# Keys of 16 of 25 node tiles made in the first graph layer's first five slots instead of in the projection

### What is the reference?

```python
def _L0_gnn_ref(feat, src, dst, ...):
    q = (feat @ Wq.T + bq).reshape(n, H, D)
    k = (feat @ Wk.T + bk).reshape(n, H, D)
    v = (feat @ Wv.T + bv).reshape(n, H, D)
    e = jnp.einsum('ehd,ehd->eh', q[src], k[dst]) * scale
    m = jax.ops.segment_max(e, dst, num_segments=n)
    ex = jnp.exp(e - m[dst])
    sa = ex / jax.ops.segment_sum(ex, dst, num_segments=n)[dst]
    rst = jax.ops.segment_sum(sa[:, :, None] * v[src], dst, num_segments=n).reshape(n, H * D)
    skip = feat @ Wskip.T + bskip
    g = sigmoid(concatenate([skip, rst, skip - rst], -1) @ Wgate.T + bgate)
    rst = layernorm(g * skip + (1 - g) * rst) * ln_w + ln_b
    return jnp.where(rst >= 0, rst, prelu_a * rst)

def _L1_gnn_ref(feat, eweight, W, b, src, dst):
    agg = jax.ops.segment_sum(feat[src] * eweight, dst, num_segments=n)
    h_neigh = agg / jnp.maximum(degree, 1.0)[:, None]
    return jnp.concatenate([h_neigh, feat], axis=-1) @ W.T + b

h = jnp.maximum(_layernorm(x), 0.0)
x = x + _L0_gnn_ref(h, ...)          # x: 3125 x 256, 53125 edges sorted by dst, 4 heads of 64
h = jnp.maximum(_layernorm(x), 0.0)
x = x + _L1_gnn_ref(h, ...)
```

### What was edited?

The keys of tiles 0 to 8 are still made in the projection, now as matmuls of their own with a weight tile `wkT`; the gate columns become a matmul of 5 columns. The keys of tiles 9 to 24 are made in slots 0 to 4 of the attention layer (3, 3, 3, 3 and 4 of them) in the three `sum_bank`s, with their bias added by a third matmul from bf16 parts, and ScalarE copies them to `kx`. The tables `maskb` and `row_any` become bf16, and `stats` and `mean` become tiles of their blocks, which makes room for `wkT` to live on.

```diff
--- before.py
+++ after.py
@@ -64,6 +64,9 @@
     BW = HEADS * U
     RH = 38
     LOADED = 20
+    KEYS_AHEAD = 9
+    KEYS_IN_SLOT = [3, 3, 3, 3, 4]
+    assert KEYS_AHEAD + sum(KEYS_IN_SLOT) == NT
 
     qv_tab = nc.dram_tensor("qv_tab", (NT * P, PITCH), F32, kind="Internal").ap()
     y_tab = nc.dram_tensor("y_tab", (NT * P, D), F32, kind="Internal").ap()
@@ -84,7 +87,7 @@
         xs = sb("xs", [P, NT, D])
         kx = sb("kx", [P, NT, D])
         wskT = sb("wskT", [P, 2, D])
-        bias_parts = sb("bias_parts", [3, 2, D], BF16)
+        bias_parts = sb("bias_parts", [3, 3, D], BF16)
         ones_b = sb("ones_b", [3, P], BF16)
         bg = sb("bg", [P, 1])
         pa = sb("pa", [P, 1])
@@ -98,8 +101,6 @@
         tile_end = sb("tile_end", [1, NT], U16)
         v_loc = sb("v_loc", [P, STEPS + U])
         v_wgt = sb("v_wgt", [P, STEPS + U])
-        stats = sb("stats", [P, NT, 6])
-        mean = sb("mean", [P, NT])
         rstd = sb("rstd", [P, NT])
         shift = sb("shift", [P, NT])
         node_id = sb("node_id", [P, NT])
@@ -119,10 +120,11 @@
             return first_tables.enter_context(nc.sbuf_tensor(name, shape, dt))
 
         v_src = ft("v_src", [P, STEPS], I32)
-        maskb = ft("maskb", [P, STEPS])
+        maskb = ft("maskb", [P, STEPS], BF16)
+        wkT = ft("wkT", [P, 2, D])
         starts = ft("starts", [P, STEPS])
         reaches = ft("reaches", [P, 2, STEPS])
-        row_any = ft("row_any", [1, STEPS])
+        row_any = ft("row_any", [1, STEPS], BF16)
 
         bank = [ctx.enter_context(nc.psum_tensor(f"bank{i}", [P, 512], F32)) for i in range(8)]
 
@@ -145,8 +147,8 @@
         def pj(name, shape, dt=F32):
             return proj.enter_context(nc.sbuf_tensor(name, shape, dt))
 
-        KW = D + 1 + HEADS
-        wT = pj("wT", [P, 2, 2 * D + KW])
+        GW = 1 + HEADS
+        wT = pj("wT", [P, 2, 2 * D + GW])
         skip_off = pj("skip_off", [P, 1])
         bias = pj("bias", [P, 4 * D])
         gate_off = pj("gate_off", [P, HEADS])
@@ -154,6 +156,8 @@
 
 
         wnat = tb("wnat", [P, 8, D])
+        stats = tb("stats1", [P, NT, 6])
+        mean = tb("mean", [P, NT])
         gate = tb("gate", [P, 3 * D])
         iota_s = tb("iota_s", [P, STEPS])
         t_row = tb("t_row", [P, STEPS])
@@ -181,9 +185,9 @@
         r_row = tb("r_row", [P, STEPS])
         rounds = tb("rounds", [1, STEPS])
         sel = tb("sel", [ER, EC, STEPS])
-        bias_in3 = tb("bias_in3", [3, 2, D])
-        bias_rest = tb("bias_rest", [3, 2, 2, D])
-        bias_piece = tb("bias_piece", [3, 3, 2, D], BF16)
+        bias_in3 = tb("bias_in3", [3, 3, D])
+        bias_rest = tb("bias_rest", [3, 2, 3, D])
+        bias_piece = tb("bias_piece", [3, 3, 3, D], BF16)
         pcol_i = tb("pcol_i", [P, 1], I32)
         node_i = tb("node_i", [P, NT], I32)
         pcol = tb("pcol", [P, 1])
@@ -268,6 +272,7 @@
                 sp.dma_start(pa[:, :], prelu_a.partition_broadcast(P)).then_inc(small_in, 16)
                 sp.dma_start(bias_in3[:, 0, :], bskip.partition_broadcast(3)).then_inc(small_in, 16)
                 sp.dma_start(bias_in3[:, 1, :], b1.partition_broadcast(3)).then_inc(small_in, 16)
+                sp.dma_start(bias_in3[:, 2, :], bk.partition_broadcast(3)).then_inc(small_in, 16)
 
                 sp.wait_ge(pad_set, 1)
 
@@ -278,7 +283,7 @@
                 pairs(body)
                 sp.wait_ge(rows_stored[0], 16 * (NT // 2 + 1) + 16)
                 sp.wait_ge(rows_stored[1], 16 * (NT // 2) + 16)
-                sp.wait_ge(small_in, 64)
+                sp.wait_ge(small_in, 80)
 
             @block.gpsimd
             def _(pool):
@@ -332,7 +337,7 @@
                             A.copy(wT[:, c, 0:2 * D], bank[2 * c][:, :]).then_inc(weights_copied, 1)
                         else:
                             A.copy(wskT[:, c, :], bank[2 * c + 1][:, D:2 * D]).then_inc(weights_copied, 1)
-                            A.copy(wT[:, c, 2 * D:3 * D], bank[2 * c + 1][:, 0:D]).then_inc(weights_copied, 1)
+                            A.copy(wkT[:, c, :], bank[2 * c + 1][:, 0:D]).then_inc(weights_copied, 1)
 
                 def normalise(T, b):
                     if T % NB == 0:
@@ -429,13 +434,17 @@
                     pe.wait_ge(hT_ready, T + 2)
                     pe.wait_ge(proj_read, T + 1)
 
-                    for n, (lo, hi) in enumerate(((0, 2 * D), (2 * D, 2 * D + KW))):
-                        if T == 0 and n == 1:
-                            pe.wait_ge(gate_turned, 1)
+                    for c in range(2):
+                        mm = T_.matmul(bank[2 + 2 * b][:, :], xs[:, T, c * P:(c + 1) * P], wT[:, c, 0:2 * D], start=(c == 0), stop=(c == 1))
+                    mm.then_inc(proj_done, 1)
+                    if T == 0:
+                        pe.wait_ge(gate_turned, 1)
+                    for c in range(2):
+                        mm = T_.matmul(bank[3 + 2 * b][:, D:D + GW], xs[:, T, c * P:(c + 1) * P], wT[:, c, 2 * D:2 * D + GW], start=(c == 0), stop=(c == 1))
+                    if T < KEYS_AHEAD:
                         for c in range(2):
-                            mm = T_.matmul(bank[2 + 2 * b + n][:, 0:hi - lo], xs[:, T, c * P:(c + 1) * P], wT[:, c, lo:hi],
-                                           start=(c == 0), stop=(c == 1))
-                        mm.then_inc(proj_done, 1)
+                            mm = T_.matmul(bank[3 + 2 * b][:, 0:D], xs[:, T, c * P:(c + 1) * P], wkT[:, c, :], start=(c == 0), stop=(c == 1))
+                    mm.then_inc(proj_done, 1)
                 pairs(body, [nothing, count_below, spread_t, pick_dst, pick_src, pick_wgt, pick_starts, count_starts, count_rows, turn_src])
 
             @block.vector
@@ -555,19 +564,19 @@
                     dve.wait_ge(weights_copied, 6)
                     for c in range(2):
                         last = V.scalar_tensor_tensor(dot[:, c, :], wskT[:, c, :], 1.0, gate_u[:, :], ALU.mult, ALU.mult,
-                                                      accum_out=wT[:, c, 3 * D:3 * D + 1])
+                                                      accum_out=wT[:, c, 2 * D:2 * D + 1])
                     V.tensor_tensor(dot[:, 3:5, :], wT[:, :, D:2 * D], gate_w[:, :].unsqueeze(1).to_broadcast([P, 2, D]), ALU.mult)
                     dve.wait_ge(bias_in, 64)
                     f(V.tensor_tensor(dot[:, 5, :], bias[:, D:2 * D], gate_w[:, :], ALU.mult))
                     V.tensor_reduce(gate_off[:, :], dot[:, 5, :].rearrange("p (h d) -> p h d", h=HEADS), AX.X, ALU.add)
-                    V.tensor_reduce(wT[:, :, 3 * D + 1:3 * D + 1 + HEADS], dot[:, 3:5, :].rearrange("p c (h d) -> p c h d", h=HEADS), AX.X, ALU.add).then_inc(gate_turned, 1)
+                    V.tensor_reduce(wT[:, :, 2 * D + 1:2 * D + GW], dot[:, 3:5, :].rearrange("p c (h d) -> p c h d", h=HEADS), AX.X, ALU.add).then_inc(gate_turned, 1)
                     f(V.scalar_tensor_tensor(dot[:, 2, :], bias[:, 3 * D:4 * D], 1.0, gate_u[:, :], ALU.mult, ALU.mult, accum_out=skip_off[:, 0:1]))
 
                 turn_gate()
 
                 def split_biases():
 
-                    dve.wait_ge(small_in, 64)
+                    dve.wait_ge(small_in, 80)
                     f(V.tensor_copy(bias_piece[:, 0, :, :], bias_in3[:, :, :]))
                     f(V.tensor_tensor(bias_rest[:, 0, :, :], bias_in3[:, :, :], bias_piece[:, 0, :, :], ALU.subtract))
                     f(V.tensor_copy(bias_piece[:, 1, :, :], bias_rest[:, 0, :, :]))
@@ -591,7 +600,8 @@
                     dve.wait_ge(proj_done, T * 2 + 2)
                     V.tensor_tensor(qv_out[:, b, D:ROW].rearrange("p (h w) -> p h w", h=HEADS)[:, :, DH],
                                     bank[3 + 2 * b][:, D + 1:D + 1 + HEADS], gate_off[:, :], ALU.add).then_inc(rows_ready, 1)
-                    V.tensor_tensor(kx[:, T, :], bank[3 + 2 * b][:, 0:D], bias[:, 2 * D:3 * D], ALU.add)
+                    if T < KEYS_AHEAD:
+                        V.tensor_tensor(kx[:, T, :], bank[3 + 2 * b][:, 0:D], bias[:, 2 * D:3 * D], ALU.add)
                     V.tensor_scalar(zs[:, T:T + 1], bank[3 + 2 * b][:, D:D + 1], skip_off[:, 0:1], None, ALU.add).then_inc(proj_read, 1)
                     if T % NB == 0 and T + NB < NT:
                         stats_of(range(T + NB, T + NB + 3))
@@ -681,6 +691,10 @@
             scaled, sums_done, sums_added = sem("v_scaled"), sem("sums_done"), sem("sums_added")
             scaled_late = sem("v_scaled_late")
             SHARED = GR - PER
+            keys_done, keys_kept = sem("keys_done"), sem("keys_kept")
+            keys_by = [KEYS_AHEAD + sum(KEYS_IN_SLOT[:n]) for n in range(len(KEYS_IN_SLOT) + 1)]
+            assert len(KEYS_IN_SLOT) < LAG - 1
+            assert all(keys_by[min(g + 1, len(KEYS_IN_SLOT))] >= min(NT, Q * (g + 2)) for g in range(LAG))
             x_back = sem("x_back")
 
             @block.gpsimd
@@ -772,6 +786,10 @@
                             scale_v(v, 2)
                         if v < SHARED:
```

(19 more changed lines are left out.)

### What did one profiled run look like?

How to read it: one execution, slowest core, us unless ns; L and a number is a source line. 1 busy time by engine, 2 the same in 40 slices (tenths; PEclk the granted TensorE clock), 3 DMA queues, 4 the chain that set the end, 5 groups by cost and what they waited for, 6 DMA issues and landing times. The chain is left out here.

```text
span 1328.1 us, 22076 instructions
## 1 busy us (share of the span) xinstructions
PE 1166.3 (88%) x5128; PEld 873.9 (66%) x5128; DVE 1071.9 (81%) x2597; ACT 893.0 (67%) x2609; POOL 811.8 (61%) x855
## 2 busy tenths in 40 slices
PE   5888789999999999999998775799999999999996
PEld 3444567777777777777774454577777777777773
DVE  5555589999999999999997894877777777677776
ACT  2121389989989998998995464567766776667650
POOL 3000777777777777777760002777777777777773
PEclk8999799999999999999998888899999999999998
DMA  6112777777777777777773003333333333333334
GB/s 192 49 55 90 207 211 213 210 216 211 217 212 213 212 214 212 212 213 213 214 201 121 0 24 99 94 106 110 108 111 112 108 110 113 108 109 107 111 115 139
DMA packets 78855, 195.60 MB, mean 147 GB/s; under 512 B 15687, under 2 KB 34668, under 8 KB 78734
## 3 DMA queue, kind: packets, MB, share of 16 engines
q0 software_dynamic: 53952, 169.45, 45.6%
q1 hardware_dynamic: 21272, 21.56, 5.2%
q10 hardware_dynamic: 3510, 3.20, 0.7%
HBM read 180.91 MB, written 13.24 MB: 146 GB/s over the span
## 5 line engine op out<-in xcount | busy, mean ns | idle before, releaser
L691 POOL DMA_INDIRECT ring<-qv_tab,v_src x440 | 429.2, 975 | 246.9 <-POOLq L230 113.1
L1363 POOL DMA_INDIRECT y_ring<-y_tab,e_idx x380 | 371.6, 978 | 244.0 <-POOLq L1085 128.5
L752 ACT ACTIVATE ring<-ring 128x65 f32<-128x65 f32 x1720 | 431.7, 335 | 0.0
L1515 DVE SCALAR_TENSOR_TENSOR kx<-bank,rdeg,kx 128x256 f32 x440 | 212.4, 483 | 121.4 <-PE bank L1464 110.0
L1445 PE MATMUL bank<-y_parts,src_hot 128*128 128x512 f32 x900 | 271.6, 432 | 11.2 <-DVE y_ring L1493 10.4
L800 PE MATMUL bank<-kx,hotT 128*128 x880 | 239.9, 398 | 42.7 <-ACT hotT L709 42.7
L1464 PE MATMUL bank<-y_ring,hot 128*128 x880 | 240.2, 395 | 34.1 <-SPq L1386 18.6
L814 PE MATMUL bank<-ring,hot 128*128 128x265 f32 x880 | 261.6, 397 | 2.2 <-DVE acc L989 2.2
L1397 ACT ACTIVATE src_hot<-src_off,piece_id 128x640 fp32r<-128x640 f32 x180 | 149.5, 831 | 143.2 <-PE bank L1445 97.1
L800 PEld LDWEIGHTS bank<-kx,hotT 128*128 128x128 f32 x880 | 163.4, 194 | 99.9 <-issue 78.6
L1464 PEld LDWEIGHTS bank<-y_ring,hot 128*128 128x128 f32 x880 | 164.7, 194 | 81.1 <-issue 51.4
(11 more groups left out here) (254 smaller groups left out, 921.1 us busy)
## 6 DMA issues: line engine op xcount, KB each, us to landing
ring<-qv_tab,v_src POOLq DMA_INDIRECT x440, 3.8
qv_tab<-qv_out SPq DMA_DIRECT2D x25, 264.0 KB, 2.1
y_ring<-y_tab,e_idx POOLq DMA_INDIRECT x380, 2.8
y_tab<-acc SPq DMA_DIRECT2D x12, 256.0 KB, 2.4
out_dram<-kx ACTq DMA_DIRECT2D x24, 128.0 KB
xs<-in_x_dram SPq DMA_DIRECT2D x4, 640.0 KB, 12.5
kx<-in_x_dram SPq DMA_DIRECT2D x4, 640.0 KB
src_i<-in_src_dram SPq DMA_DIRECT2D x36, 64.0 KB, 2.9
```

What stands on the lines that cost most here:

```text
L691: pool.indirect_dma_start(one_step(r, 0, PITCH), None, qv_tab, bass.IndirectOffsetOnAxis(ap=v_src[:, r:r + 1], axis=0)).then_inc(got[r % R ...
L752: A.activation(part, part, ACT.Copy, scale=one_step(r, EX + h, EX + h + 1)).then_inc(scaled, 1)
L1363: pool.indirect_dma_start(y_ring[:, e % RH, :], None, y_tab, bass.IndirectOffsetOnAxis(ap=e_idx[:, e:e + 1], axis=0)).then_inc(y_got[e % R ...
L1515: V.scalar_tensor_tensor(row, bank[r % SB][:, 0:D], rdeg[:, bass.ds(tiles[r % U], 1)], row, ALU.mult, ALU.add).then_inc(sums_added, 1)
```

### What were the times without the change?

| what | before |
|---|---|
| median of 3 runs | 1327.09 us |
| profiled execution: its own time / its span | 1329.97 us / 1328.1 us |
| span busy: TensorE / VectorE / ScalarE / GpSimd | 88% / 81% / 67% / 61% |
| first block (tables and projection) | 0 to about 129 us |
| attention layer | about 129 to 700 us |
| 300 to 500 us: TensorE / VectorE / ScalarE busy | 186.12 / 191.05 / 181.79 us of 200 |
| biases split into bf16 parts (L570 to L578) | from 87.8 to 91.1 us |

### Did it help?

Run time stayed within half a per cent, up by 0.35%.

The changed kernel took 1330.68 us (median of 42 runs, 1327.43 to 1343.31) against 1327.48 us for the kernel before (42 runs, 1321.8 to 1333.24): ratio 1.0035, 95% interval 1.0022 to 1.0047. By this ratio it is 0.35% slower, less than the half per cent that bounds "within noise" in the forecast but clear of the measurement's uncertainty. The medians differ by less, 3.2 us or 0.24%, because the changed kernel has a tail: 10 of its 42 runs took over 1335 us, and none of the kernel before did. The means differ by 4.6 us.

What follows compares the result with a forecast made beforehand. TensorE was taken to pace the late projection, and a late first sum never to be caught up, with VectorE 95% busy later. Projection -3.5 us plus slots +5 us gave +1.5 us: 1328.5 us, range 1320 to 1337.

Steps and rivals of the forecast that it cites:

- A late tile costs 0.48 us less in the projection: Projection, tiles 9 to 24: four passes shrink from 261 columns (0.22 us) to 5 (0.1 us each), saving 0.48 us a tile.
- This holds for the last 12 tiles, 5.8 us: Projection: only the last 12 tiles are paced by TensorE, so the saving there is 5.8 us.
- The wider splitting of the biases costs 1 us net: Projection: biases half as wide again add about 1 us net.
- The short passes of tiles 0 to 8 cost 1.5 us on the path: Projection: four added short passes in each of tiles 0 to 8 cost about 1.5 us on the path.
- The projection ends 3 to 4 us earlier: End of the projection: after savings and added work it comes 3 to 4 us earlier.
- A key costs 0.95 us at full clock: Slots 0 to 4: four 256-column passes and a short one each take 0.95 us, or 1.95 us at half clock.
- Slot 0 falls into half clock: First layer's slots: slot 0 adds 5 us; the others add 3 us each where TensorE had about 2 us free.
- The first chunk's scores come 8 us later: First layer, by slot 4: the scores of the first chunk come some 8 us later.
- A busy TensorE holds its clock afterwards, which gives 3 us back: First layer, after the first chunk's scores: TensorE holds its clock where it had fallen to 0.50, giving back about 3 us.
- The strongest way to the other side: Short passes cost 0.06 us, slots' keys fit into waits for gathered rows: 1320 us; chance of over 0.5% faster 0.17.

### Why was the prediction right?

The forecast was 1328.5 us with a range of 1320 to 1337 us, "within half a per cent" as the likeliest outcome; the kernel took 1330.68 us against 1327.48 us. The forecast took 3.5 us off for a shorter projection and added 5 us for longer slots. Both signs were right; what was measured is 2 us above the forecast, because the projection gives back less than was summed.

The words used here: the projection handles node tiles one after another; each tile's rows are turned (transposed by TensorE) and then multiplied. Stretches in it are counted from the turning of a tile, as tile 5. "Turning 1" and "turning 2" are the turnings of the scores of the attention layer's first and second chunk, counted from the start of its first slot. Half and full clock are granted clocks of 0.50 and 1.00, the levels of 1.2 and 2.4 GHz.

The main cause of the measured outcome: moving 16 keys out of the projection makes the first layer's first slots 4.8 us longer, through time on TensorE, and the projection gives only about 1.7 us of it back. With the keys left out of the slots the kernel took 1326.17 us, where the changed kernel took 1332.42 us on the same chip. With a third of each key's TensorE time and all copies, waits and banks kept, it took 1326.15 us. The 4.8 us are not caught up later: from the first slot to the block between the layers it took 597.2 and 597.8 us changed, and 592.9 and 592.8 us in two kernels that make no keys in the slots (left out in one, all in the projection in the other).

The difference of 4.8 and 1.7 us, 3.1 us, lies close to the 3.2 us between the medians, but that is partly chance. The other stretches of the profiles differ too (means of two profiles each, changed less before): up to tile 5 by -1.7 us, from turning 2 to the block between the layers by -1.9, in that block by +3.6, behind it by -0.8. They nearly cancel.

Point by point:

1. **A late tile costs 0.48 us less in the projection.** Right. The pace went from 2.82 to 2.33 us a tile. Four passes shrink from 261 columns to 5, and a 5-column pass took 0.09 us from start to start; 0.1 had been estimated from the turnings of 128 columns. The Trainium skill, page "TensorE: Matmul & The Clock Gate", section "LDWEIGHTS (loading the stationary operand)", gives the time of a weight load in ns as its columns divided by 1.2, from which about 107 ns is the estimate for 128 columns; the measured 0.09 us is a little less, and it decides.

2. **This holds for the last 12 tiles, 5.8 us.** This is the step that was too large. From the turning of tile 15 to the first slot (11 projections) the kernel before took 39.38 and 39.63 us, the changed one 34.85 and 35.85 us: 4.2 us less between the means. The turnings of tiles 15 and 19 wait for normalised rows, and the second of these waits grew from 0.44 to 0.97 us; the wait for VectorE before the first slot grew from 6.12 to 6.42 us. Half clock follows the wait at tile 15 in all four profiles and takes part of the rest in one of them. A faster TensorE meets VectorE's pace.

3. **The wider splitting of the biases costs 1 us net.** Right in place, too large in size. It grew from 4.49 us (86.64 to 91.13; it starts at 86.64 us, not at 87.8) to 5.96 us (89.27 to 95.23) on VectorE, in front of the scaling that TensorE waits for. From the turning of tile 11 to that of tile 15 it took 15.20 us before and 15.43 us changed: the shorter tiles gained nothing there and only 0.2 us was lost. The wait at tile 15, before and after (timelines of TensorE):

```profile
93.49 0.69 PE L419 MATMUL bank<-ident,h_buf 128*128 128x128 f32 x2 [3.03 <-ACT h_buf L340]
```

```profile
97.25 0.69 PE L424 MATMUL bank<-ident,h_buf 128*128 128x128 f32 x2 [4.70 <-ACT h_buf L345]
```

4. **The short passes of tiles 0 to 8 cost 1.5 us on the path.** Right, a little low. In each of the five tiles from tile 5 on a tile takes 0.42 us more (6.20 for 5.78 us in three of them), 2.1 us together. The passes before them hid in a wait for VectorE: the first table matmul started at 38.51 and 38.72 us before, after a wait of 2.43 us, and at 38.85 and 38.04 us changed, after one of 2.00 us. With keys and gate columns in one matmul again in tiles 0 to 8 the interval was 5.78 us, the stretch from the turning of tile 5 to the first slot 84.98 instead of 87.93 to 88.50 us, and the kernel took 1325.42 us.

5. **The projection ends 3 to 4 us earlier.** Too much. From the turning of tile 5 to the first slot it took 89.61 and 90.19 us before, 88.50 and 87.93 us changed: 1.7 us less. The bare times of the first slot's start (132.87 and 134.94, 132.10 and 129.02 us) hold differences of the clock around 40 us as well and should not be read as the gain.

6. **A key costs 0.95 us at full clock.** Too low. A key costs 1.27 us from start to start (163.41 to 164.68): a bias matmul with three rows adds 0.21 us, and the four 256-column passes with the change of operand take 1.06 us, not 0.85. Sixteen keys are 20.3 us.

7. **Slot 0 falls into half clock, its keys cost 1.95 us each, 5 us more in that slot; each of the others adds about 1 us.** Wrong, in the other direction: slot 0's three keys took 3.71 us in one profile (138.21 to 141.92) and 4.00 us in the other, as TensorE had full clock within the first of them. Compared with the kernel before, the next slot's turning was late by 0.8 us after slot 0, by 3.3 after slot 1, 6.1 after slot 2 and 7.4 us after slot 3 in the first pair of profiles, and by 3.2, 6.0, 7.5 and 8.4 us in the second. The price forecast for slot 0 was paid in slots 1 and 2, where a key's higher cost stood.

8. **The first chunk's scores come 8 us later.** Right in size: 28.41 and 27.70 us after the first slot's start before, 36.09 and 36.58 us changed, 8.3 us later. It was met with some luck, as the errors of points 6 and 7 cancel. Of the keys' 20.3 us 8.6 us went into waits: before, TensorE idled 9.46 us between the first slot's start and this turning (seven waits of 0.76 to 1.29 us and one of 3.33 us), changed only 0.82 us. VectorE had waited 7.7 us for gathered rows in this stretch before, and not at all in the changed kernel.

9. **A busy TensorE holds its clock afterwards, which gives 3 us back.** Right: from the first turning of scores to the second it took 26.95 and 26.40 us before and 23.17 and 23.20 us changed, 3.5 us less. Before, the granted clock was 0.50 from 165 to 170 us, after the wait of 3.33 us; changed, it was 1.00. The same eight spreading passes after turning 1, before and then changed:

```profile
167.02 3.78 PE L800 MATMUL bank<-kx,hotT 128*128 x8
```

```profile
171.94 1.99 PE L825 MATMUL bank<-kx,hotT 128*128 x8
```

   The clock alone does not give the time back. With keys of a third of the time TensorE kept full clock there as well, and the stretch took 27.25 us, because VectorE waited 5.9 us for gathered rows. In the changed kernel it did not wait for them between the two turnings; that they were there because the scores came late is a reading, which no run tests by itself. The delay at the second turning is 4.8 us (means of 54.73 and 59.52 us); +5 had been forecast.

10. **The strongest way to the other side, keys hidden in waits and 1320 us.** Its first half exists and needs a smaller key: with keys of about 0.43 us the first scores came after 27.75 us, as before. With 1.27 us a key the waits are full after the first half of them. But 1320 us was out of reach even so: with these small keys the kernel took 1326.15 us and with none in the slots 1326.17 us, since the projection gives back only 1.7 us.

What stays open: the block between the two layers took 94.4 and 96.0 us before and 99.7 and 97.9 us changed. At its start TensorE fell to half clock in both profiles of the changed kernel, after 1.77 us of idling, and in neither of before, after 1.42 us. Over all kernels profiled here, half clock followed in four of five profiles with 1.77 us (blocks of 97.9 to 99.7 us; 95.5 us in the fifth, with the reduced keys) and in none of three with 1.42 us (94.4 to 96.4 us). It can't be the main cause: with the slots' keys left out this block took 98.0 us and the kernel was still faster than before. In return both profiles of before have half clock inside the first layer. Whether any of this belongs to a kernel or to the single execution the runs do not say; it is also open what makes 10 of 42 runs of the changed kernel take over 1335 us.

The kernel that makes all keys in the projection as separate matmuls took 1336.40 us: against it the move into the slots gains, against the kernel before it does not, because there keys and gate columns are one matmul.

### What carries over to other kernels?

Count the idle time of an engine in the stretch where work is to be moved, slot by slot, and compare it with the work from start to start, small helper matmuls included: 20.3 us of keys, put into 9.5 us of waits, delayed what follows by 8.3 us although the banks used were idle. Idle banks are not idle TensorE. Where work is queued ahead of a chain that others wait for, as the keys were ahead of the scores, an in-order engine makes the whole chain wait. And compare stretches between the same two instructions in several profiles of each kernel: here the stretches up to and from the first slot agreed within 0.5 to 1.3 us, while the start of the first slot moved by 3.1 us between two executions of one kernel.

Splitting a narrow group of columns off a wider matmul costs its weight loads again: the 5 columns took 0.36 us in four passes, where four passes of 261 columns had taken about 0.88 us (4 x 261 x 0.84 ns): 0.5 us a tile is left of the gain, and where the keys stay the split is a loss of 0.42 us a tile.

### What was not expected of the hardware?

- A pass of 5 columns took 0.09 us, and one bf16 matmul with three rows in the array and 256 columns 0.21 us, as much as a float32 pass of 256 columns (0.84 ns x 256).
- Filling TensorE's waits kept its clock up behind them: after the first scores eight spreading passes took 1.99 us in both profiles of the changed kernel and 3.78 and 3.61 us in those of the kernel before, where a wait of 3.33 and 2.18 us came first. Earlier in the layer the same difference is no sign of the change: in slot 1 these passes took 1.99 us in the changed kernel and 3.78 us in one profile of the kernel before, but 1.99 us in its second, without any keys in the waits:

```profile
142.08 1.99 PE L800 MATMUL bank<-kx,hotT 128*128 x8 [0.76 <-ACT hotT L709]
```
- TensorE's clock early in the program moved whole stretches between executions of one kernel: the changed kernel turned tile 5 at 43.60 us in one profile and at 41.09 us in the other, and started the first slot at 132.10 and 129.02 us. Only intervals from a common instruction on could be compared.
